# Scores of two cross attentions as products of 32 rows, two tiles at a time

### Which function is being tuned?

```python
q = (norm(x) @ Wq + bq) * 8 ** -0.5        # 4 x 16 heads x 32 x 8
k = ctx @ Wk + bk                          # 4 x 16 heads x 512 x 8
v = ctx @ Wv + bv
s = q @ k.T                                # 4 x 16 x 32 x 512
s = clip(s, -1e4, 1e4)                     # first layer only
p = softmax(s)                             # over the 512 context rows
x = x + (p @ v) @ Wo + bo
```

### What does the change do?

- Scores: TensorE makes two tiles in a row, each as a product of 32 rows (the 8 x 4 rows of its four heads) at its own row offset, into two neighbouring banks. There is one masked query of 512 columns for all sequences.
- VectorE clips two tiles in one operation of 1,024 columns and takes their two maxima in another; in the first attention the guard, now in place in PSUM, also spans two tiles. The exponentials stay one per tile.
- In both attentions VectorE copies out the even turned tiles and ScalarE the odd ones.
- The reciprocals are spread to 128 columns by GpSimd in the first attention, and ScalarE copies their turned form out in both.
- Keys and values of the first attention are made in other iterations and banks. The weighted sums use one bank instead of two.

```diff
-        clipped = k3T[:, 0:1024].rearrange("p (a k) -> p a k", a=2)
-        guard_out = k3T[:, 1024:1536]
+        clipped = k3T[:, :].rearrange("p (a k) -> p a k", a=2)
...
-        L0_KEYS = {-1: (0, 4), 0: (1, 5), 1: (2, 6), 3: (3, 6)}
-        L0_VALUES = {2: (0, 7), 4: (1, 7), 5: (2, 6), 6: (3, 7)}
+        PAIRS = NG // 2
+        L0_KEYS = {-1: ((0, 4),), 0: ((1, 5), (2, 6)), 1: ((3, 7),)}
+        L0_VALUES = {1: ((0, 6),), 2: ((1, 6), (2, 7)), 3: ((3, 7),)}
+        scored_pair = [psum[:, 1024 * k:1024 * k + 1024] for k in range(2)]
+        qd = big_a[:, 0:512]
...
-            pool.wait_ge(load["late"], 16)
-            n.done(pool.tensor_scalar(u_half[:, :], w("lstm_u"), 0.5, None, ALU.mult))
+            pool.wait_ge(load["early_rest"], 16)
+            for b in range(B):
+                pool.wait_ge(rden_ready, b + 1)
+                if b:
+                    pool.wait_ge(inverse_in_psum, b)
+                pool.tensor_tensor(inverse[:, :, :], w("head32").unsqueeze(1).to_broadcast([128, HG, 32]),
+                                   rden[:, b * HG:(b + 1) * HG].unsqueeze(2).to_broadcast([128, HG, 32]), ALU.mult).then_inc(inverse_ready, 1)
+                if b == 1:
+                    pool.wait_ge(load["late"], 16)
+                    n.done(pool.tensor_scalar(u_half[:, :], w("lstm_u"), 0.5, None, ALU.mult))
...
-                for i in range(NG + 2):
-                    if i < NG:
-                        g = g0 + i
+                for p in range(PAIRS + 3):
+                    if p >= 4 and p % 2 == 0:
+                        b = (p - 4) // 2
+                        act.wait_ge(inverse_in_psum, B * layer + b + 1)
+                        if b:
+                            act.wait_ge(own_ready, B * layer + b)
+                        act.copy(turned_inverse[:, :], banks[7][:, 384:512]).then_inc(inverse_out, 1)
+                    if p < PAIRS:
                         if layer == 0:
 
-
-                            act.wait_ge(clip_ready, g + 1)
-                            if g >= 1:
-                                act.wait_ge(guard_read, g)
-                            act.activation(guard_out[:, :], banks[i % 2][:, :], ACT.Tanh,
-                                           accum_out=nan_sum[:, i:i + 1]).then_inc(guard_read, 1)
-                        act.wait_ge(negmax_ready, g + 1)
-                        if g >= 2:
-                            act.wait_ge(probsT_in_psum, g - 1)
-                        src = clipped[:, i % 2, :] if layer == 0 else banks[i % 2][:, :]
-                        act.activation(probs[:, i % 2, :], src, ACT.Exp, bias=negmax[:, i:i + 1],
-                                       accum_out=den[:, i:i + 1]).then_inc(probs_ready, 1)
-                    if layer == 0 and i in (0, 1, 3):
-                        context_keys(0, *L0_KEYS[i])
-                    if layer == 0 and 2 <= i <= NG + 1:
-                        j = i - 2
+                            act.wait_ge(clip_ready, p + 1)
+                            act.activation(scored_pair[p % 2], scored_pair[p % 2], ACT.Tanh, accum_out=nan_sum[:, p:p + 1]).then_inc(guard_read, 1)
+                        act.wait_ge(negmax_ready, PAIRS * layer + p + 1)
+                        for k in range(2):
+                            i = 2 * p + k
+                            if i >= 2:
+                                act.wait_ge(probsT_in_psum, g0 + i - 1)
+                            src = clipped[:, p % 2, k * SK:(k + 1) * SK] if layer == 0 else banks[2 * (p % 2) + k][:, :]
+                            act.activation(probs[:, k, :], src, ACT.Exp, bias=negmax[:, i:i + 1],
+                                           accum_out=den[:, i:i + 1]).then_inc(probs_ready, 1)
+                    if layer == 0:
+                        for b, bank in L0_KEYS.get(p, ()):
+                            context_keys(0, b, bank)
+                    if 1 <= p <= PAIRS:
+                        j = 2 * p - 1
                         act.wait_ge(probsT_in_psum, g0 + j + 1)
-                        if j % HG == 0 and j >= 2 * HG:
+                        if j % 4 == 1 and j >= 2 * HG:
                             act.wait_ge(pc_in_psum, B * layer + j // HG - 1)
-                        act.copy(probs_turned(0, j), banks[2 + j % 2][:, :]).then_inc(probsT_ready, 1)
+                        act.copy(probs_turned(layer, j), banks[5][:, :]).then_inc(turned_act, 1)
...
-                def scores(i):
-                    b = i // HG
-                    if i % 4 == 0:
-                        pe.wait_ge(qbd_ready, B * layer + b + 1)
+                def scores(p):
+                    b = p // 2
+                    if p % 2 == 0:
+                        pe.wait_ge(qbd_ready, layer + 1)
                         pe.wait_ge(keys_ready, B * layer + b + 1)
-                    if i >= 2:
+                    if layer == 1 and p == 1:
+                        pe.wait_ge(weights_ready, 4)
+                    if p >= 2:
                         if layer == 0:
-                            pe.wait_ge(guard_read, g0 + i - 1)
+                            pe.wait_ge(guard_read, p - 1)
                         else:
-                            pe.wait_ge(probs_ready, g0 + i - 1)
-                    pe.matmul(banks[i % 2][:, :], big_a[:, i * 128:(i + 1) * 128], big_b[:, b * SK:(b + 1) * SK],
-                              start=True, stop=True).then_inc(scores_in_psum, 1)
+                            pe.wait_ge(probs_ready, g0 + 2 * p - 2)
+                    for k in range(2):
+                        hg = 2 * (p % 2) + k
+                        rows_ = slice(32 * hg, 32 * hg + 32)
+                        ins = pe.matmul(banks[hg][:, :], qd[rows_, b * 128:(b + 1) * 128], big_b[rows_, b * SK:(b + 1) * SK],
+                                        start=True, stop=True)
+                    ins.then_inc(scores_in_psum, 1)
+
+                def copied(i):
+
+                    pe.wait_ge((turned_dve, turned_act)[i % 2], PAIRS * layer + i // 2 + 1)
 
                 def turn_probs(i):
                     pe.wait_ge(probs_ready, g0 + i + 1)
                     if i >= 2:
-                        pe.wait_ge(probsT_ready, g0 + i - 1)
-                    elif layer == 1:
+                        copied(i - 2)
+                    elif layer == 0:
+                        pe.wait_ge(keys_ready, i + 1)
+                    else:
                         pe.wait_ge(weights_ready, 4)
                     for c in range(CK):
-                        ins = pe.transpose(banks[2 + i % 2][:, c * 128:(c + 1) * 128], probs[:, i % 2, c * 128:(c + 1) * 128], ident)
+                        ins = pe.transpose(banks[4 + i % 2][:, c * 128:(c + 1) * 128], probs[:, i % 2, c * 128:(c + 1) * 128], ident)
...
-                        pe.wait_ge(probsT_ready, g0 + HG * (b + 1))
-                        pe.wait_ge(v_ready, B * layer + b + 1)
-                        if b >= 2:
-                            pe.wait_ge(own_ready, B * layer + b - 1)
+                        copied(4 * b + 2)
+                        copied(4 * b + 3)
+                        pe.wait_ge(v_ready, B * layer + max(b + 1, 2 if layer == 0 else 0))
+                        if b:
+                            pe.wait_ge(own_ready, B * layer + b)
                     for hg in range(HG):
                         k = b * CK + c
-                        ins = pe.matmul(banks[4 + b % 2][32 * hg:32 * hg + 32, 0:128], big_c[:, k * D + 32 * hg:k * D + 32 * hg + 32],
+                        ins = pe.matmul(banks[6][32 * hg:32 * hg + 32, 0:128], big_c[:, k * D + 32 * hg:k * D + 32 * hg + 32],
                                         probs_turned(layer, b * HG + hg)[:, c * 128:(c + 1) * 128],
                                         start=c == 0, stop=c == CK - 1, skip_group_check=True)
...
+                for p in range(PAIRS + 3):
+                    if p < PAIRS:
+                        scores(p)
+                    if layer == 0 and p in L0_KEYS:
+                        for b, bank in L0_KEYS[p]:
+                            if b == 1:
+                                pe.wait_ge(load["ctxT_rest"], 16)
+                            context_keys(0, b, bank)
+                    if 1 <= p <= PAIRS:
+                        turn_probs(2 * p - 2)
+                        turn_probs(2 * p - 1)
+                    if layer == 0 and p in L0_VALUES:
+                        for b, bank in L0_VALUES[p]:
+                            if b == 0:
+                                pe.wait_ge(load["early_rest"], 16)
+                            pe.wait_ge(keys_ready, 4 if bank == 7 else 3)
+                            if b == 1:
+                                pe.wait_ge(v_ready, 1)
+                            if b == 3:
+                                pe.wait_ge(v_ready, 3)
+                            context_values(0, b, bank)
+                    if 3 <= p < PAIRS + 3:
```

(155 more changed lines are left out.)

### What does the profiler show before the change?

The page is one execution under the profiler, slowest core; times in us unless marked ns, Lnnn a source line. Parts: engine busy times, 40 slices in busy tenths (PEclk is TensorE's granted clock), DMA queues, the critical chain, the costliest instruction groups (busy, mean ns, idle before and its releaser), DMA issues.

```text
span 291.9 us, 5614 instructions
## 1 busy us (share of the span) xinstructions
PE 264.2 (91%) x2156; PEld 203.2 (70%) x2156; DVE 184.7 (63%) x507; ACT 121.8 (42%) x319; POOL 45.8 (16%) x48
## 2 busy tenths in 40 slices
PE   8799997787969997989779999999799889988996
PEld 7376555656935555778767777798699556877996
DVE  1779795665569788483866868532457552353875
ACT  1498993346465441554214555523232131511220
POOL 3002000000029000000041056004000038300000
PEclk9999999999999999999999999999999999999999
DMA  5799997000000000000056000009100410000000
GB/s 172 225 415 431 407 428 291 0 2 0 2 1 1 0 2 2 0 2 0 1 159 274 2 0 3 1 9 381 44 2 0 183 71 0 2 1 2 0 2 9
DMA packets 4046, 25.76 MB, mean 88 GB/s; under 512 B 499, under 2 KB 1139, under 8 KB 2357
## 3 DMA queue, kind: packets, MB, share of 16 engines
q1 hardware_dynamic: 4020, 25.41, 22.5%
HBM read 25.35 MB, written 0.07 MB: 87 GB/s over the span
## 4 chain that ended last, share of the span: by engine, by line
PE 72%; DVE 16%; ACT 5%; issue 5%; POOL 1%; POOLq 0%; DVEq 0%; ACTq 0%
PE psum L749 9%; PE psum L969 9%; PE psum L982 6%; PE psum L872 5%; PE psum L895 4%; PE psum L759 4%; PE psum L771 3%; PE psum L723 2%; PE psum L886 2%; PE psum L1194 2%; PE psum L1247 2%; PE psum L729 2%; PE psum L1113 2%; PE psum L861 1%; PE psum L904 1%
## 5 line engine op out<-in xcount | busy, mean ns | idle before, releaser
L749 PE MATMUL psum<-big_b,big_a 128*128 128x512 f32 x64 | 34.5, 623 | 4.0 <-DVE big_a L1304 2.4
L407 POOL TENSOR_TENSOR nw<-nw,minus_half 128x1 f32<-128x1 f32 x13 | 7.2, 551 | 168.4 <-DVE nw L1284 138.3
L759 PEld LDWEIGHTS psum<-early,probs 128*128 128x128 f32 x128 | 15.8, 141 | 16.7 <-issue 14.5
L575 ACT ACTIVATE probsT<-psum 128x256 f32<-128x256 f32 (+2 forms) x24 | 11.6, 488 | 30.4 <-PE psum L969 30.3
L1550 DVE SCALAR_TENSOR_TENSOR act_a<-probsT,psum 128x256 f32<-128x256 f32 (+2 forms) x24 | 13.3, 552 | 16.3 <-ACT probsT L575 16.2
L969 PE MATMUL psum<-xnT,f_w 128*128 128x128 f32 x160 | 20.5, 278 | 0.8 <-DVE big_a L1559 0.8
L759 PE MATMUL psum<-early,probs 128*128 128x128 f32 x128 | 19.3, 273 | 1.4 <-ACT kv L514 1.1
L969 PEld LDWEIGHTS psum<-xnT,f_w 128*128 128x128 f32 x160 | 18.9, 192 | 1.4 <-DVE big_a L1559 1.4
L982 PE MATMUL psum<-f_w,big_a 128*128 128x128 f32 x128 | 17.9, 278 | 2.1 <-DVE x L1567 1.9
L543 ACT ACTIVATE probs<-psum,negmax 128x512 f32<-128x512 f32 x16 | 11.0, 687 | 17.7 <-DVE negmax L1416 16.2
L1416 DVE TENSOR_REDUCE negmax<-psum 128x1 f32<-128x512 f32 x16 | 11.0, 688 | 11.0 <-PE psum L872 10.9
(11 more groups left out here) (372 smaller groups left out, 588.0 us busy)
## 6 DMA issues: line engine op xcount, KB each, us to landing
f_w<-in_f_w SPq DMA_DIRECT2D x3, 1024.0 KB, 17.0
late<-in_late SPq DMA_DIRECT2D x1, 2954.5 KB, 13.0
f_w<-in_f_w SPq DMA_DIRECT2D x1, 2048.0 KB, 22.0
f_w<-in_f_wg SPq DMA_DIRECT2D x1, 2048.0 KB, 7.8
f_w<-in_f_wd SPq DMA_DIRECT2D x2, 1024.0 KB, 9.0
f_wg<-in_f_wg SPq DMA_DIRECT2D x1, 1536.0 KB, 28.0
f_wu<-in_f_wu SPq DMA_DIRECT2D x1, 1536.0 KB, 27.3
f_wd<-in_f_wd SPq DMA_DIRECT2D x1, 1536.0 KB, 29.1
```

What stands on the lines that cost most here:

```text
L575: act.activation(tg[:, e % 2, 0:C], banks[e % 2][:, 0:C], ACT.Tanh, scale=0.5).then_inc(tanh_ready, 1)
L749: pe.matmul(banks[i % 2][:, :], big_a[:, i * 128:(i + 1) * 128], big_b[:, b * SK:(b + 1) * SK], start=True, stop=True).then_inc(scores_in_ ...
L759: ins = pe.transpose(banks[2 + i % 2][:, c * 128:(c + 1) * 128], probs[:, i % 2, c * 128:(c + 1) * 128], ident)
```

### How fast was the old version?

| what | value |
|---|---|
| timed runs | 293.27, 296.0, 296.04 us (median 296.0) |
| profiled execution | 293.97 us, span 291.9 us |
| TensorE busy, of the span | 264.2 us (91%) |
| VectorE | 184.7 us (63%) |
| ScalarE | 121.8 us (42%) |
| GpSimd | 45.8 us (16%) |
| chain that ended last | TensorE 72%, VectorE 16%, ScalarE 5% |
| score products (line 749), on that chain | 9% of the span |

### What happened to the run time?

Change in run time: +1.8%.

The changed kernel takes 300.2 us (median of four launches, 298.51 to 302.17) where the kernel before takes 296.02: a ratio of 1.0176, 95% interval 1.0093 to 1.026. It is slower, by more than the noise; I had forecast 290.5 us. Medians and ranges here are over all launches of a kernel, ratios over those within 1.5% of its fastest.

A forecast was written before the change was run, and what follows sets the result against it. The prediction took both attention loops as bound by TensorE, with VectorE becoming the limit in the first. Gains of 3.5 + 1 + 1 = 5.5 us took 296.0 to 290.5 us, range 285.5 to 295.

The forecast's parts named there:

- full overlap: Score products in both attentions: all four passes of a pair overlap, giving 286 us in total.
- Scores of two tiles in about 1.3 us instead of 1.7 to 2.1: Score products on different 32 rows: only the middle two of four passes overlap, about 1.3 us per pair.
- Second attention, 3.1 us per pair and 3.5 plus 1 us gained: Second loop: pair from about 3.7 to 3.1 us, 3 to 4 us over seven pairs; masked query 1.94 to 1.2.
- the three terms of the 3.1 us: Second loop, per pair: scores about 1.3 us, transposes 0.88, weighted products 0.7.
- First attention, VectorE the limit, 1 us gained, tail unchanged: First loop: VectorE 32 us against TensorE's 32.25, about 1 us won; tail (maximum, two exponentials, turn, copy, products) stays.
- Bubbles in the handing over: Both loops: scores don't overlap, VectorE's new load and coarser handing over of pairs add bubbles, about 299 us.
- The sum: Whole kernel: 3.5 + 1 + 1 = 5.5 us gained, from 296.0 to 290.5 us.

The follow-up runs named there:

- the order mended: Changed kernel with the inverse turned behind the next pair's scores and the products for the mean spread over four iterations, no extra work: 294.49 us.
- a first form of the added transposes: Changed kernel plus identity transposes ahead of TensorE's waits in both attentions, some writing to the bank where weighted sums are still added up: 292.97 us, ratio 0.9965.

### Why was the prediction wrong?

**Main cause.** In the two attentions the changed kernel leaves TensorE with less work and longer waits, and its granted clock falls to half there. The traced launch has four stretches at half speed (about 32.1 to 35.5, 42.3 to 56.0, 90.1 to 100.4 and 247.1 to 254.0 us); that of the kernel before has none. With nothing added but 106 identity transposes, which TensorE does where it would wait, the traced launch kept its full clock and the time went from 1.0176 of the kernel before to 0.9843 (289.93 us). In the traces that is 9.6 us of span (296.7 to 287.1): 4.0 up to the norm behind the first attention, 3.2 in the second, and 2.3 in a block of the fourth layer whose code is the same in both. The kernel before has such transposes at other waits already (`keep_warm` and `fill` in its code), but none inside the two attention loops that were changed.

**The step that failed** is a silent one: the prediction took every duration at the full clock, which the trace of before showed everywhere, and treated freed TensorE time as a gain or at worst as idle. It named full overlap and bubbles (waits of VectorE for coarser steps) as the ways out of its range, not the clock. The same score pair took 1.06 us at full speed and 2.00 at half, eight transposes 1.03 and 1.90. The Trainium skill, TensorE: Matmul & The Clock Gate, "What's actually happening", says that the throttled state is the default and that activity lifts it. The trace agrees as far as it goes: TensorE was busy 2.12 of 5.40 us from 85 to 90.4 us, where the clock fell, and the clock came back after 9.8 us of work without a pause.

**Scores of two tiles in about 1.3 us instead of 1.7 to 2.1** (two of the four passes overlapping): right in kind and too high; 1.06 us at full speed. The row groups overlap fully: at the start of the second attention four products on four groups of 32 rows took 1.15 us together, where the same four took 3.70 us as products of 128 rows in an otherwise equal kernel.

```profile
86.14 1.15 PE psum L771 x8
```

The Trainium skill, TensorEngine Tiling, "Key Properties", says that different tiles of the array can work in parallel; two products in 1.06 us, where one product of 512 columns took 0.86 to 1.13 us in the trace of before, agree with that.

**Second attention, 3.1 us per pair and 3.5 plus 1 us gained**: right at full speed, in part by luck. With the clock kept by the added transposes it took 34.19 us from norm to norm instead of 38.58, 4.4 us less, at 2.9 to 3.2 us per pair. But the three terms of the 3.1 us were too high (1.3, 0.88 and 0.7 us forecast; 1.06, 0.87 and 0.57 measured, 2.5 together), and what makes up for it is a term that the sum lacked: some 0.4 us per pair, filled by the transposes, in which TensorE would wait. In the changed kernel as it is, half speed left 1.15 us of the gain.

**First attention, VectorE the limit, 1 us gained, tail unchanged**: half right. At full speed the last clip came 2.9 us earlier (39.62 against 42.52), but from there to the output product it took 9.65 us instead of 7.02, and part of that is the pair itself: from the start of the last clip to the end of the last exponential it is 3.95 us in the changed kernel (41.27 to 45.22), 2.17 before (42.52 to 44.69). The net gain was 0.3 us. The tail was the mis-sized term; the clock then added about 2.4 us to it (12.08 against 9.65).

**Bubbles in the handing over**, the way to a loss that the prediction did name at 299 us, are real but second. That figure came close to the 300.2 measured by luck: it supposed scores that don't overlap, and they do. In the changed kernel VectorE waited 1.6 and 2.6 us for scores, behind the turned inverse and behind the products for the mean; with the clock kept the second wait was 1.0 us. With the inverse turned behind the next scores and the products for the mean spread out, and nothing else, the median was level with the kernel before (294.49 against 294.46 us), and the launches scattered from 291.05 to 298.92 us with their granted clock. With the clock kept the same move was worth 2.3 us (ratio 0.978 together). With scores of 128 rows and all else as changed, the kernel kept its clock in both attentions but for the start of the first and still took 1.0213. The loss is in the first attention: 56.21 us to the norm behind it against 51.24 before, while the second took 38.37 against 38.58. So the rest of the change costs time there by itself, and the short products pay for it.

**The sum**: 5.5 us forecast, 4.8 us of span measured at full speed (291.9 to 287.1). The total was near for a chip that keeps its clock, although some of its terms were off.

**Open**: why the clock falls where it does in a given launch. That waiting makes it fall is supported by the added transposes but not pinned down: from 81 to 86 us TensorE of the kernel before was busy only 2.27 of 5.00 us and kept full speed. The block in the fourth layer lost its clock in the changed kernel and with the order mended; it kept it in the kernels with added transposes, and with scores of 128 rows and no added transposes too, though its code is the same in all. So what brings back its 2.3 us isn't shown. Moving the turned inverse alone gave 0.999 with runs from 293.81 to 306.05; how much of that gain is the clock isn't shown.

### What carries over to other kernels?

Work taken off TensorE is a gain only while what is left keeps its clock: after such a change read the granted clock by stretch first, and where it has fallen put identity transposes into TensorE's waits, in a bank that no other engine uses at that time and in which no sums are still being added up, before judging the change. And when tiles are handed on in pairs, look at what stands ahead of the next scores in TensorE's queue: a small product that waits for another engine's copy holds up the whole pair.

### What was not expected of the hardware?

- Half speed came in code that was not changed: the late block took 33.56 us instead of 31.27.
- It differs from launch to launch. In three traces (a first form of the added transposes, scores of 128 rows, the inverse moved alone) the clock fell at 10 to 11 us, near the first scores, where the traces of the kernel before and of the changed one had full speed. The kernel before isn't free of it either: over the launches beside the experiments, those with a mean granted clock of 1.0 took 292.67 to 293.98 us, the others (0.988 to 0.994) 294.45 to 296.18.
- Kernels that lose the clock more scatter more (291.05 to 298.92 us with the order mended); the one with added transposes in free banks does not (four launches, 288.92 to 290.24).
- Products on different groups of 32 rows, each of two passes of 512 columns, overlap fully: two take 1.06 us together and four 1.15, where one product of 128 rows takes 0.86 to 1.13.
